# The second LayerNorm's sums of squares: from ScalarE and GpSimd to TensorE

## The chip, the cores and the metric

One Trainium2 chip, eight cores. Each core runs the same program on its own 1024 tokens, and no core waits for another. A run's time is that of the slowest core, in microseconds (us). TensorE does the matmuls, VectorE and ScalarE work on SBUF (the memory beside the engines) and PSUM (where matmuls leave their results), GpSimd (POOL) works on SBUF; SP and POOL also issue the DMAs. Engines run on their own and meet through semaphores.

## The reference, cut to what matters

```
x = x + attention(layernorm(x))           # 32 query heads, summed over 4 per key head
x = x + ffn(layernorm(x))                 # x @ kernel + bias + LoRA (own and shared)

def layernorm(x):                         # over the 4096 features of a token
    m = mean(x); v = var(x)
    return (x - m) / sqrt(v + 1e-5)
```

The second line is where the change lies. Its LayerNorm needs for each token the mean of the squares of 4096 centred values.

## The kernel before

All activations lie feature-major: the partitions hold 128 features, the columns tokens. A core has two halves of 512 tokens (`c` = 0, 1); a half of the second LayerNorm's centred input is 32 tiles of 128 x 512 in bf16, `xc2(c, 0)` to `xc2(c, 31)`. The order of every engine's work is written out by hand, with semaphores between engines: names with `t_` are raised by TensorE, `v_` by VectorE, `a_` by ScalarE, `p_` by POOL, `d_` by DMAs.

*The first part* centres the input, takes its variance and makes keys, values and queries. Its variance comes from `gram(u)`: TensorE multiplies each 128-token block of a tile with itself (line 918), over the 32 feature tiles into one PSUM block, whose diagonal holds the sums of squares; VectorE picks the diagonal with the identity (line 565), and `variance(u)` adds it up over the partitions with a matrix of 1/4096.

*The attention loop* has 64 steps, `t` = 0 to 63 and a last one that finishes. In a step TensorE makes the scores of step `t` (line 1106), transposes the probabilities of step `t-1` (lines 1119 and 1125) and multiplies them with the values (line 1136); VectorE takes the row maximum (715) and copies half of the transposed block (720); ScalarE copies the other half (874), takes the exponential (879), scales the output (861) and copies its transpose into `O_fm` (866). Line 1136 waits for that copy of the step before. Between these TensorE does fill work; from step 58 on that is the output projection.

*The output projection (Wo)* is a list of 66 items: for each half one `("m", c)`, which gives the mean of the new tokens, and 32 `("w", c, ft)`, 8 matmuls each (line 1074). Items 0 to 20 go into the steps from 58 on, three a step, the others follow the loop over six PSUM banks; an item may use a bank again when VectorE has read it (`v_xn`). `wo_work` on VectorE adds the residual (line 699, waits for its DMA) and subtracts the mean (line 703), which gives `xc2(c, ft)`. Half 0's residual tiles `xt0` are eight buffers; SP writes each sum to memory, and loads the next tile into a buffer when it is free again; half 1's (`xt1`) are loaded whole. Behind each item ScalarE squares the tile (`square2`, line 844, into two buffers `sq2`), inside the steps three items late and ahead of the copy into `O_fm`, and POOL adds the squares into `accq2` (lines 515 and 518). POOL's queue holds, between these additions, the loads of `last` and `lbst` and the first `ker` halves, each behind its wait on `t_wo`. `variance2(c)` on TensorE (line 1149) sums `accq2` over the partitions: half 0 after item `("w", 1, 6)`, half 1 behind the first main products of half 1. ScalarE takes the square root (`sd2`, line 890), VectorE the reciprocal (785).

*The FFN* runs over 32 feature blocks `o`, each half 32 main matmuls (`ker_main`, line 1167) and one for LoRA (line 1170). `ker_main(0, 0)` waits for all 64 sums of VectorE; `lora_a(c)` (line 1181) makes the LoRA input, ScalarE copies it (`Ax`, line 899, behind both `sd2`), and line 1170 waits for that. VectorE scales with the reciprocal and adds bias and residual (790, 795).

Of the kernel before, what the change touches and what calls it, by code (L numbers as in the profile page):

```python
# [9 lines left out]
AF = mybir.ActivationFunctionType  # L10
ALU = mybir.AluOpType
# [99 lines left out]
WO_FILL = {}  # L111
# [5 lines left out]
N_WO_FILL = _w  # L117
# [21 lines left out]
def build_nc():  # L139
# [16 lines left out]
    last = din("last", [128, 1024])  # L156
# [94 lines left out]
    with contextlib.ExitStack() as stx:  # L251
        def mk(nm):
            return stx.enter_context(nc.semaphore(nm))
# [16 lines left out]
        d_out0 = [mk(f"d_out0_{i}") for i in range(8)]  # L270

        t_m, t_g, t_v, t_job, t_s, t_tr, t_o = (mk(n) for n in ("t_m", "t_g", "t_v", "t_job", "t_s", "t_tr", "t_o"))
        t_ot, a_on = mk("t_ot"), mk("a_on")
        t_m2, t_wo, t_v2, t_ax, t_y = (mk(n) for n in ("t_m2", "t_wo", "t_v2", "t_ax", "t_y"))

# [93 lines left out]
        def run_gpsimd(e):  # L369
# [137 lines left out]
                    e.dma_start(out=kbuf[o % 5][:, hf * 2048:(hf + 1) * 2048],  # L507
                                in_=ker[o][:, hf * 2048:(hf + 1) * 2048]).then_inc(d_k[o % 5][hf], 16)

            for n in range(64):  # L510
                if n == 32:
                    e.wait_ge(t_v2, 1)
                e.wait_ge(a_sq2, n + 1)
                if n % 32 == 0:
                    ins = e.tensor_copy(accq2[:, :], sq2[n % 2][:, :])
                else:
                    e.wait_ge(p_q2, n)
                    ins = e.tensor_tensor(accq2[:, :], accq2[:, :], sq2[n % 2][:, :], ALU.add)  # L518
                ins.then_inc(p_q2, 1)
                if n == 48:  # L520
                    e.wait_ge(t_wo, 48)
                    e.dma_start(out=A3[:, :, 32:64], in_=last.rearrange("p (kc r) -> p kc r", r=32)).then_inc(d_lc, 16)
                    e.dma_start(out=B_cat[32:64, :], in_=lbst).then_inc(d_lc, 16)
                if n in (52, 56, 60):
                    e.wait_ge(t_wo, n)
                    ker_in((n - 52) // 4)
            e.wait_ge(t_wo, 64)
            ker_in(3)
            e.wait_ge(t_v2, 2)
# [6 lines left out]
        def run_vector(e):  # L536
# [175 lines left out]
            for t in range(65):  # L712
                if t < 64:
                    e.wait_ge(t_s, t + 1)
                    e.tensor_reduce(nmx[:, t % 2:t % 2 + 1], psS[:, :], AX.X, ALU.max, negate=True).then_inc(v_mx, 1)  # L715
                fills(t, 0)
                fills(t, 1)
                if t >= 1:
                    e.wait_ge(t_tr, 2 * t)
                    e.tensor_copy(PT[1][:, :], psTb[:, :]).then_inc(v_cp, 1)  # L720
                if t < 64:
                    e.wait_ge(a_e, t + 1)
                    r = rs[:, t % 2:t % 2 + 1]
                    e.reciprocal(r, sexp[:, t % 2:t % 2 + 1]).then_inc(v_p, 1)
                fills(t, 2)
                if t in WSUM_AT:
                    w = WSUM_AT[t]
                    e.wait_ge(d_ws[w % 2], 16 * (w // 2 + 1))
                    e.tensor_reduce(wsp[:, w * 8:(w + 1) * 8], wsb[w % 2].rearrange("p (ft kc f) -> p kc ft f", ft=2, kc=8),
                                    AX.XY, ALU.add).then_inc(v_ws, 1)  # L730
                    if w == 15:
                        e.wait_ge(v_ws, 16)
                        mine(e.tensor_reduce(wsum, wsp.rearrange("p (w kc) -> p kc w", w=16), AX.X, ALU.add))
                        settle()
                        mine(e.tensor_scalar(wsum, wsum, 1.0 / 4096, None, ALU.mult))
                        settle()
                        mine(e.tensor_copy(wsh, wsum))
                        settle()
                        e.tensor_tensor(wsl, wsum, wsh, ALU.subtract).then_inc(v_ws, 1)
                for i, a in QADD_AT.get(t, []):  # L740
                    n = SL[("q", i, 1)]
                    k = 6 * (i - 1) + a
                    if a < 2:
                        e.wait_ge(d_w[SLOT[n]][a], 16 * ARRIVED[n])
                    else:
                        e.wait_ge(v_qa, k - 1)
                    e.wait_ge(d_q[a % 2], 16 * (k // 2 + 1))
                    dst = ring[SLOT[n]][:, (a % 2) * 2048:(a % 2 + 1) * 2048]
                    e.tensor_tensor(dst, dst, qt_b[a % 2][:, :], ALU.add).then_inc(v_qa, 1)
                for k in LORA_AT.get(t, []):  # L750
                    e.wait_ge(d_lst[k % 2], 16 * (k // 2 + 1))
                    n = k % 16
                    if k == 0:
                        e.wait_ge(d_small, 32)
                    if k == 16:
                        e.wait_ge(v_lo, 1)
                    if n == 0:
                        e.tensor_scalar(lacc[:, :], lst[k % 2][:, :], gate_s[:, 0:1], None, ALU.mult).then_inc(v_l, 1)
                    else:
                        e.wait_ge(v_l, k)  # L760
                        e.scalar_tensor_tensor(lacc[:, :], lst[k % 2][:, :], gate_s[:, n:n + 1], lacc[:, :],
                                               ALU.mult, ALU.add).then_inc(v_l, 1)
                    if n == 15:
                        e.wait_ge(v_l, k + 1)
                        e.tensor_copy(lbf[:, :], lacc[:, :]).then_inc(v_lo, 1)
                    if k == 31:

                        e.wait_ge(v_lo, 2)
                        for i in range(8):
                            e.tensor_scalar(mB[:, i * 128:(i + 1) * 128], idn[:, :], mcol[:, i:i + 1], 4096.0,  # L770
                                            ALU.mult, ALU.mult).then_inc(v_mc, 1)
            for w in range(N_WO_FILL, len(WO)):
                wo_work(w)
                if WO[w] == ("w", 1, 31):

                    e.wait_ge(t_wo, 48)
                    e.memset(B_cat[64:128, :], 0.0).then_inc(v_z, 1)
                    e.memset(Ax[64:128, :], 0.0).then_inc(v_z, 1)

            for o in range(32):  # L780
                for c in (0, 1):
                    if o == 0:
                        e.wait_ge(a_sd2, c + 1)
                        r = rB[:, c * 512:(c + 1) * 512]
                        mine(e.reciprocal(r, r))
                        settle()
                    n = 2 * o + c
                    src = bank(n % 6)
                    e.wait_ge(t_y, n + 1)
                    mine(e.tensor_tensor(src, src, rB[:, c * 512:(c + 1) * 512], ALU.mult))  # L790
                    x = x1(o) if c else xnb[o % 8][:, :]
                    if c == 0:
                        e.wait_ge(d_xn[o % 8], 16 * (o // 8 + 1))
                    settle()
                    e.scalar_tensor_tensor(x, src, bias_s[:, o:o + 1], x, ALU.add, ALU.add).then_inc(v_y, 1)


        def run_scalar(e):
# [34 lines left out]
            v_copy(N_PH1 + 8)  # L833
            v_copy(N_PH1 + 9)

            def square2(n):
                c, ft = divmod(n, 32)
                e.wait_ge(v_c2, n + 1)
                if n == 0:

                    e.wait_ge(d_lo[1], 16)
                if n >= 2:
                    e.wait_ge(p_q2, n - 1)
                e.activation(sq2[n % 2][:, :], xc2(c, ft), AF.Square).then_inc(a_sq2, 1)  # L844

            def fills(t, place):
                for n, _, k1 in FILL.get((t, place), []):
                    if k1 == 32 and JOBS[n][0] == "V":
                        v_copy(n)

                for w in WO_FILL.get((t, place), []):
                    if w >= 3 and WO[w - 3][0] == "w":
                        square2(32 * WO[w - 3][1] + WO[w - 3][2])

            def o_scale(i):

# [32 lines left out]
                e.wait_ge(t_v2, c + 1)  # L889
                e.activation(rB[:, c * 512:(c + 1) * 512], psT[:, :], AF.Sqrt, bias=ceps).then_inc(a_sd2, 1)  # L890

            for w in range(N_WO_FILL - 3, len(WO)):
                if WO[w][0] == "w":
                    square2(32 * WO[w][1] + WO[w][2])
            sd2(0)
            sd2(1)
            for c in (0, 1):
# [4 lines left out]
        def run_tensor(e):  # L902
# [237 lines left out]

            o_turn(63)

            def variance2(c):
                e.wait_ge(p_q2, 32 * c + 32)
                if c == 0:
                    e.wait_ge(v_cp, 64)
                else:
                    e.wait_ge(a_sd2, 1)
                e.matmul(psT[:, :], onesf[:, :], accq2[:, :], start=True, stop=True).then_inc(t_v2, 1)

            for w in range(N_WO_FILL, len(WO)):
                wo_item(w)
                if WO[w] == ("w", 1, 6):
                    variance2(0)

            def ker_main(o, c):
# [26 lines left out]

            ker_main(0, 0)
            lora_a(0)
            ker_main(0, 1)
            variance2(1)
            e.wait_ge(a_ax, 1)
# [97 lines left out]
```

## Time and profile before

| | |
|---|---|
| time, median of three runs | 1523.05 us (1521.1 to 1524.45) |
| the profiled execution | 1524.69 us, of which the span of the slowest core, 3, is 1523.1 |
| spans of cores 0 to 7 | 1500.7, 1516.4, 1507.9, 1523.1, 1501.4, 1515.9, 1503.2, 1518.3 us |
| busy on core 3 | TensorE 1397.0 us (92%), VectorE 733.8 (48%), ScalarE 305.7 (20%), POOL 209.2 (14%) |
| core 3: last attention step with Wo items ends | about 957 us |
| core 3: Wo products end, first FFN product begins | about 1039, 1044.87 us |

The span runs from a core's first to its last instruction. A row of the timeline merges equal instructions (`x8`) and gives in brackets how long the engine sat idle before them and what ended that. Ends of matmuls are modelled, so a row's duration runs a little over the start of the next; the distance between starts is the pace. The granted clock is the share of TensorE's 2.4 GHz that the chip let through; single moments have 1.2 or 2.4 GHz, a stretch gives the mean.

### The profile page before, as it was taken

The page shows a single profiled execution, that of the slowest core. Times are in us where ns is not written, and L with a number is a line of the kernel's source. Part 1 is how long each engine was busy: PE and PEld are TensorE (multiplying, and loading weights), DVE is VectorE, ACT ScalarE, POOL GpSimd, SP SyncE. Part 2 cuts the span into 40 slices and gives each one's busy share as a digit, 9 for nine tenths or more (in the row PEclk, how much of TensorE's full clock was granted, in tenths as well). Part 3 has the DMA queues.
Part 4 walks back from the last instruction along what each step waited for, and adds up shares of the span by engine and source line. Part 5 has one row for each costly group of instructions (what it writes and reads, how often), then busy time and mean ns, then how long its engine had stood idle before and what let it go on. Part 6 is the DMA issues. An engine that isn't in the chain of part 4 may idle for free.

```text
span 1523.1 us, 25006 instructions; the slowest of 8 cores (1500.7 to 1523.1 us)
## 1 busy us (share of the span) xinstructions
PE 1397.0 (92%) x9592; PEld 842.3 (55%) x9592; DVE 733.8 (48%) x772; ACT 305.7 (20%) x471; POOL 209.2 (14%) x286
## 2 busy tenths in 40 slices
PE   2589999999999899989889779998999999999998
PEld 1368579886566476546655445443444444444443
DVE  5666535043556577666667568696222122121121
ACT  0000001110344344434444345332000000000000
POOL 0000100110011111100000004686000000000000
PEclk9799999999999999999999989999999999999999
DMA  8935946792978897877674896848855655655621
GB/s 209 264 110 134 220 90 167 110 218 49 151 115 144 136 151 126 140 164 164 139 159 112 180 201 182 253 161 124 186 116 127 145 116 126 145 118 125 131 63 42
DMA packets 73664, 221.35 MB, mean 145 GB/s; under 512 B 15888, under 2 KB 15888, under 8 KB 67344
## 3 DMA queue, kind: packets, MB, share of 16 engines
q0 software_dynamic: 35264, 117.98, 47.7%
q1 hardware_dynamic: 38288, 101.78, 20.0%
q8 instruction: 82, 1.34, 0.3%
q14 instruction: 30, 0.25, 0.1%
HBM read 312.01 MB, written 25.69 MB: 222 GB/s over the span
## 4 chain that ended last, share of the span: by engine, by line
PE 67%; DMA 14%; DVE 8%; issue 7%; ACT 2%; POOL 0%; SPq 0%; DVEq 0%; ACTq 0%; POOLq 0%
PE psS L1167 20%; PE psF L955 11%; PE psF L1167 9%; PE psS L955 5%; PE psF L969 5%; PE psS L969 4%; PE psO L1136 3%; PE psS L1106 3%; DMA xt<-xres 2%; DMA ring<-wq 2%; DVE stats L715 2%; DMA qt<-wq 2%; DMA ring<-wk 2%; DMA lst<-lbt 2%; DMA lst<-lat 2%
## 5 line engine op out<-in xcount | busy, mean ns | idle before, releaser
L955 PE MATMUL psF<-xc,ring 128*128 128x512 bf16 (+1 forms) x1184 | 264.7, 371 | 4.6 <-DVE xc L558 4.1
L955 PEld LDWEIGHTS psF<-xc,ring 128*128 128x128 bf16 x1184 | 113.2, 99 | 115.6 <-issue 10.2
L1167 PE MATMUL psS<-xc,kbuf 128*128 128x512 bf16 x704 | 157.0, 381 | 6.0 <-DVE xt L699 6.0
L715 DVE TENSOR_REDUCE stats<-psS 128x1 f32<-128x2048 f32 x64 | 146.5, 2288 | 32.5 <-PE psS L1106 32.3
L790 DVE TENSOR_TENSOR psS<-psS,rB 128x512 f32<-128x512 f32 x44 | 30.8, 699 | 251.1 <-PE psS L1170 251.1
L969 PE MATMUL psF<-ring,xc 128*128 128x256 bf16 x1184 | 139.6, 274 | 0.0
L879 ACT ACTIVATE P_tm<-psS,stats 128x2048 bf16<-128x2048 f32 x64 | 125.7, 1964 | 45.7 <-DVE stats L715 44.4
L969 PEld LDWEIGHTS psF<-ring,xc 128*128 128x128 bf16 x1184 | 115.0, 99 | 17.3 <-issue 0.6
L955 PE MATMUL psS<-xc,ring 128*128 128x256 bf16 (+1 forms) x672 | 101.3, 314 | 23.1 <-DVE xc L558 12.7
L1167 PEld LDWEIGHTS psS<-xc,kbuf 128*128 128x128 bf16 x704 | 69.1, 98 | 90.5 <-issue 8.7
L955 PEld LDWEIGHTS psS<-xc,ring 128*128 128x128 bf16 x672 | 68.4, 103 | 54.5 <-issue 26.9
L1167 PE MATMUL psS<-xc_1b,kbuf 128*128 128x512 bf16 x440 | 98.6, 379 | 0.0
L969 PE MATMUL psS<-ring,xc 128*128 128x256 bf16 x864 | 96.3, 273 | 0.0
L518 POOL TENSOR_TENSOR accq<-accq,sq 128x512 f32<-128x512 f32 x62 | 88.8, 1433 | 38.5 <-ACT sq L844 31.6
L874 ACT ACTIVATE PT<-psT 128x1024 bf16<-128x1024 bf16 x64 | 65.5, 1024 | 135.6 <-PE psT L1119 135.6
L969 PEld LDWEIGHTS psS<-ring,xc 128*128 128x128 bf16 x864 | 84.4, 98 | 9.9
L1136 PE MATMUL psO<-V_own,PT 128*128 128x128 bf16 x512 | 41.8, 228 | 51.0 <-ACT O_fm L866 51.0
L507 POOL DMA_DIRECT2D kbuf<-ker x64 | 34.0, 534 | 367.0 <-PE psS L1170 233.1
L1136 PEld LDWEIGHTS psO<-V_own,PT 128*128 128x128 bf16 x512 | 34.0, 102 | 68.8 <-issue 62.2
L1167 PEld LDWEIGHTS psS<-xc_1b,kbuf 128*128 128x128 bf16 x440 | 43.0, 98 | 51.9
L720 DVE COPY PT<-psT 128x1024 bf16<-128x1024 bf16 x64 | 44.0, 687 | 56.3 <-PE psT L1125 56.3
L1167 PE MATMUL psF<-xc,kbuf 128*128 128x512 bf16 x320 | 70.7, 379 | 0.0
(142 smaller groups left out, 1646.1 us busy)
## 6 DMA issues: line engine op xcount, KB each, us to landing
kbuf<-ker POOLq DMA_DIRECT2D x64, 512.0 KB, 8.6
stgA<-xln SPq DMA_DIRECT2D x24, 1024.0 KB, 15.7
qt<-wq POOLq DMA_DIRECT2D x42, 512.0 KB, 9.2
ring<-wk POOLq DMA_DIRECT2D x32, 512.0 KB, 11.6
ring<-wv POOLq DMA_DIRECT2D x32, 512.0 KB, 14.2
ring<-wq POOLq DMA_DIRECT2D x22, 512.0 KB, 10.4
wsb<-wo POOLq DMA_DIRECT2D x16, 512.0 KB, 7.7
lst<-lat SPq DMA_DIRECT2D x16, 512.0 KB, 6.1
```

What stands on the lines that cost most here:

```text
L507: e.dma_start(out=kbuf[o % 5][:, hf * 2048:(hf + 1) * 2048], in_=ker[o][:, hf * 2048:(hf + 1) * 2048]).then_inc(d_k[o % 5][hf], 16)
L518: ins = e.tensor_tensor(accq2[:, :], accq2[:, :], sq2[n % 2][:, :], ALU.add)
L715: e.tensor_reduce(nmx[:, t % 2:t % 2 + 1], psS[:, :], AX.X, ALU.max, negate=True).then_inc(v_mx, 1)
L720: e.tensor_copy(PT[1][:, :], psTb[:, :]).then_inc(v_cp, 1)
L790: mine(e.tensor_tensor(src, src, rB[:, c * 512:(c + 1) * 512], ALU.mult))
L874: e.activation(PT[0][:, :], psTb[:, :], AF.Copy).then_inc(a_cp, 1)
L879: e.activation(P_tm[t % 2][:, :], psS[:, :], AF.Exp, bias=nmx[:, t % 2:t % 2 + 1], accum_out=sexp[:, t % 2:t % 2 + 1]).then_inc(a_e, 1)
L955: ins = e.matmul(dst, ring[w][:, kc * 128:(kc + 1) * 128], x, start=(kc == 0), stop=(kc == 31))
L969: ins = e.matmul(bank(BANK[n])[:, 0:256], xc[:, LN_SLOT[unit], kc, (t % 2) * 128:(t % 2 + 1) * 128], ring[SLOT[s]][:, (kc % 16) * 256:(kc ...
L1106: ins = e.matmul(psS[:, n * 512:(n + 1) * 512], Q_own[h % 2][:, qt * 128:(qt + 1) * 128], k, start=True, stop=True)
L1136: ins = e.matmul(psO[:, 0:128], PT[blk // 8][:, (blk % 8) * 128:(blk % 8 + 1) * 128], V_blk(blk, h * 128, (h + 1) * 128), start=(blk == 0) ...
L1167: e.matmul(bank(n % 6), kbuf[o % 5][:, kc * 128:(kc + 1) * 128], xc2(c, kc), start=(kc == 0), stop=False)
```

## The change

`square2` and all its calls go, and so do POOL's copies and additions. TensorE gets `gram2(c)`: for each of four blocks of 128 tokens, 32 matmuls of a tile's block with itself into `psT`. `gram2(0)` stands after Wo item `("w", 1, 6)`, where `variance2(0)` stood; that moves behind `("w", 1, 10)`. `gram2(1)` stands between `lora_a(0)` and `ker_main(0, 1)`. VectorE gets `diag2(c)`, which picks the diagonals out of `psT` into `accq2`: for half 0 after its work on item `("w", 1, 8)`, for half 1 ahead of the first reciprocal. POOL now goes straight to the loads of `last`, `lbst` and `ker`, with the same waits on `t_wo`.

```diff
--- before.py
+++ after.py
@@ -270,6 +270,7 @@
         d_out0 = [mk(f"d_out0_{i}") for i in range(8)]
 
         t_m, t_g, t_v, t_job, t_s, t_tr, t_o = (mk(n) for n in ("t_m", "t_g", "t_v", "t_job", "t_s", "t_tr", "t_o"))
+        t_g2, v_d2 = mk("t_g2"), mk("v_d2")
         t_ot, a_on = mk("t_ot"), mk("a_on")
         t_m2, t_wo, t_v2, t_ax, t_y = (mk(n) for n in ("t_m2", "t_wo", "t_v2", "t_ax", "t_y"))
 
@@ -507,23 +508,12 @@
                     e.dma_start(out=kbuf[o % 5][:, hf * 2048:(hf + 1) * 2048],
                                 in_=ker[o][:, hf * 2048:(hf + 1) * 2048]).then_inc(d_k[o % 5][hf], 16)
 
-            for n in range(64):
-                if n == 32:
-                    e.wait_ge(t_v2, 1)
-                e.wait_ge(a_sq2, n + 1)
-                if n % 32 == 0:
-                    ins = e.tensor_copy(accq2[:, :], sq2[n % 2][:, :])
-                else:
-                    e.wait_ge(p_q2, n)
-                    ins = e.tensor_tensor(accq2[:, :], accq2[:, :], sq2[n % 2][:, :], ALU.add)
-                ins.then_inc(p_q2, 1)
-                if n == 48:
-                    e.wait_ge(t_wo, 48)
-                    e.dma_start(out=A3[:, :, 32:64], in_=last.rearrange("p (kc r) -> p kc r", r=32)).then_inc(d_lc, 16)
-                    e.dma_start(out=B_cat[32:64, :], in_=lbst).then_inc(d_lc, 16)
-                if n in (52, 56, 60):
-                    e.wait_ge(t_wo, n)
-                    ker_in((n - 52) // 4)
+            e.wait_ge(t_wo, 48)
+            e.dma_start(out=A3[:, :, 32:64], in_=last.rearrange("p (kc r) -> p kc r", r=32)).then_inc(d_lc, 16)
+            e.dma_start(out=B_cat[32:64, :], in_=lbst).then_inc(d_lc, 16)
+            for n in (52, 56, 60):
+                e.wait_ge(t_wo, n)
+                ker_in((n - 52) // 4)
             e.wait_ge(t_wo, 64)
             ker_in(3)
             e.wait_ge(t_v2, 2)
@@ -769,8 +759,17 @@
                         for i in range(8):
                             e.tensor_scalar(mB[:, i * 128:(i + 1) * 128], idn[:, :], mcol[:, i:i + 1], 4096.0,
                                             ALU.mult, ALU.mult).then_inc(v_mc, 1)
+            def diag2(c):
+                e.wait_ge(t_g2, c + 1)
+                if c == 1:
+                    e.wait_ge(t_v2, 1)
+                e.tensor_tensor(accq2.rearrange("p (a t) -> p a t", a=4), psT.rearrange("p (a t) -> p a t", a=4),
+                                idn[:, :].unsqueeze(1).to_broadcast([128, 4, 128]), ALU.mult).then_inc(v_d2, 1)
+
             for w in range(N_WO_FILL, len(WO)):
                 wo_work(w)
+                if WO[w] == ("w", 1, 8):
+                    diag2(0)
                 if WO[w] == ("w", 1, 31):
 
                     e.wait_ge(t_wo, 48)
@@ -780,6 +779,8 @@
             for o in range(32):
                 for c in (0, 1):
                     if o == 0:
+                        if c == 0:
+                            diag2(1)
                         e.wait_ge(a_sd2, c + 1)
                         r = rB[:, c * 512:(c + 1) * 512]
                         mine(e.reciprocal(r, r))
@@ -833,24 +834,10 @@
             v_copy(N_PH1 + 8)
             v_copy(N_PH1 + 9)
 
-            def square2(n):
-                c, ft = divmod(n, 32)
-                e.wait_ge(v_c2, n + 1)
-                if n == 0:
-
-                    e.wait_ge(d_lo[1], 16)
-                if n >= 2:
-                    e.wait_ge(p_q2, n - 1)
-                e.activation(sq2[n % 2][:, :], xc2(c, ft), AF.Square).then_inc(a_sq2, 1)
-
             def fills(t, place):
                 for n, _, k1 in FILL.get((t, place), []):
                     if k1 == 32 and JOBS[n][0] == "V":
                         v_copy(n)
-
-                for w in WO_FILL.get((t, place), []):
-                    if w >= 3 and WO[w - 3][0] == "w":
-                        square2(32 * WO[w - 3][1] + WO[w - 3][2])
 
             def o_scale(i):
 
@@ -889,9 +876,6 @@
                 e.wait_ge(t_v2, c + 1)
                 e.activation(rB[:, c * 512:(c + 1) * 512], psT[:, :], AF.Sqrt, bias=ceps).then_inc(a_sd2, 1)
 
-            for w in range(N_WO_FILL - 3, len(WO)):
-                if WO[w][0] == "w":
-                    square2(32 * WO[w][1] + WO[w][2])
             sd2(0)
             sd2(1)
             for c in (0, 1):
@@ -1140,17 +1124,27 @@
 
             o_turn(63)
 
-            def variance2(c):
-                e.wait_ge(p_q2, 32 * c + 32)
+            def gram2(c):
+                e.wait_ge(v_c2, 32 * c + 32)
                 if c == 0:
                     e.wait_ge(v_cp, 64)
                 else:
                     e.wait_ge(a_sd2, 1)
+                for a in range(0, 512, 128):
+                    for kc in range(32):
+                        x = xc2(c, kc)[:, a:a + 128]
+                        ins = e.matmul(psT[:, a:a + 128], x, x, start=(kc == 0), stop=(kc == 31))
+                ins.then_inc(t_g2, 1)
+
+            def variance2(c):
+                e.wait_ge(v_d2, c + 1)
                 e.matmul(psT[:, :], onesf[:, :], accq2[:, :], start=True, stop=True).then_inc(t_v2, 1)
 
             for w in range(N_WO_FILL, len(WO)):
                 wo_item(w)
                 if WO[w] == ("w", 1, 6):
+                    gram2(0)
+                if WO[w] == ("w", 1, 10):
                     variance2(0)
 
             def ker_main(o, c):
@@ -1183,6 +1177,7 @@
 
             ker_main(0, 0)
             lora_a(0)
+            gram2(1)
             ker_main(0, 1)
             variance2(1)
             e.wait_ge(a_ax, 1)
```

## Rows read from the trace of the kernel before

**Rows 1.** Cores: span and mean granted TensorE clock of each.
```profile
core 3: 1523.1 us, clock 0.975
...
core 5: 1515.9 us, clock 0.975
```

**Rows 2.** Chain that ended last, core 3, 936 to 941: start us, us, what.
```profile
938.43 1.04 ACT sq L844 x2
939.47 0.18 ACT O_fm L866
...
939.79 1.05 PE psO L1136 x16
```

**Rows 3.** TensorE's timeline, core 3: start us, us, what [idle before <- releaser].
```profile
914.09 0.61 PE L1136 MATMUL psO<-V_own,PT 128*128 128x128 bf16 x8 [0.52 <-ACT O_fm L866]
...
948.35 0.61 PE L1136 MATMUL psO<-V_own,PT 128*128 128x128 bf16 x8 [0.52 <-ACT O_fm L866]
```

**Rows 4.** Timeline of VectorE, core 3, in the second half of Wo.
```profile
993.47 0.68 DVE L699 TENSOR_TENSOR xt<-xt,psS 128x512 f32<-128x512 f32 x1
994.26 0.69 DVE L703 TENSOR_TENSOR xc_1a<-xt,mB 128x512 bf16<-128x512 f32 x1
994.87 0.68 DVE L699 TENSOR_TENSOR xt<-xt,psF 128x512 f32<-128x512 f32 x1
...
1003.73 0.68 DVE L699 TENSOR_TENSOR xt<-xt,psS 128x512 f32<-128x512 f32 x1
1004.51 0.97 DVE L703 TENSOR_TENSOR xc_1a<-xt,mB 128x512 bf16<-128x512 f32 x1
1005.41 0.68 DVE L699 TENSOR_TENSOR xt<-xt,psF 128x512 f32<-128x512 f32 x1
```

**Rows 5.** Timeline of GpSimd, core 3, in the same stretch.
```profile
996.96 26.46 POOL L518 TENSOR_TENSOR accq<-accq,sq 128x512 f32<-128x512 f32 x16
...
1031.90 1.11 POOL L507 DMA_DIRECT2D kbuf<-ker  x2
```

**Rows 6.** Timeline of VectorE, core 3, where the second half of Wo begins.
```profile
987.88 0.69 DVE L699 TENSOR_TENSOR xt<-xt,psF 128x512 f32<-128x512 f32 x1 [2.38 <-DMA xt<-xres]
...
990.21 0.69 DVE L699 TENSOR_TENSOR xt<-xt,psS 128x512 f32<-128x512 f32 x1 [0.24 <-DVE mB L686]
```

**Rows 7.** Timeline of TensorE, core 3, from Wo into the FFN.
```profile
991.26 3.62 PE L1074 MATMUL psS<-O_fm,wo_sb 128*128 128x512 bf16 x16
...
994.72 1.02 PE L1149 MATMUL psT<-accq,onesf 128*128 128x512 f32 x2
...
1044.87 8.48 PE L1167 MATMUL psS<-xc,kbuf 128*128 128x512 bf16 x32 [5.97 <-DVE xt L699]
...
1053.29 7.09 PE L1181 MATMUL psO<-xc,A_cat 128*64 128x512 bf16 x32
...
1069.77 0.38 PE L1170 MATMUL psS<-Ax,B_cat 128*128 128x512 bf16 x1 [1.51 <-ACT Ax L899]
```

**Rows 8.** Timeline of TensorE, cores 5 (two rows) and 2 (the last).
```profile
1039.09 7.07 PE L1167 MATMUL psS<-xc,kbuf 128*128 128x512 bf16 x32 [1.96 <-DVE xt L699]
1046.08 7.09 PE L1181 MATMUL psO<-xc,A_cat 128*64 128x512 bf16 x32
...
1031.08 7.07 PE L1167 MATMUL psS<-xc,kbuf 128*128 128x512 bf16 x32 [1.32 <-DVE xt L699]
```

**Rows 9.** Windows, core 3: stretch, length, busy by engine, granted clock, DMA, GB/s.
```profile
1045.00:1053.00 8.00, 8.00 (x32) 3.31 (x31) 6.09 (x4) 3.86 (x5) 7.48 (x9) 0.83 0.98 164
```

**Rows 10.** Line 918, core 3: TensorE's timeline, then the weight loads' duration ns min/median/max.
```profile
243.65 3.74 PE L918 MATMUL psO<-xc 128*128 128x128 bf16 x64
247.23 3.66 PE L969 MATMUL psS<-ring,xc 128*128 128x256 bf16 x32
...
L918 PEld LDWEIGHTS psO<-xc x512: 97/98/98, 37.9 to 370.3; 128*128 128x128 bf16 x171
```

**Rows 11.** Line 565 on core 3: duration ns min/median/max.
```profile
L565 DVE TENSOR_TENSOR accq<-psO,idn x8: 424/425/425, 44.7 to 370.6; 128x256 f32<-128x256 f32 x8
```

## The prediction

> **What bounds the kernel now.** I read the spans of the cores first: core 3 ends last, at 1523.1 us, and the time of a run is that of its slowest core, so the sum is made on core 3; core 5, at 1515.9, is kept beside it [rows 1]. Then the chain of work that ended last, in order of time, around the lines that the change touches. Inside one of the last attention steps it runs through ScalarE: the exponential, then two squares of the second LayerNorm (1.04 us), then the small copy into O_fm, and only then TensorE's next product [rows 2]. TensorE's timeline shows the same from the other side: the product on line 1136 starts after 0.52 us of idle that O_fm's copy ends. I counted five such rows on core 3, from 914.09 to 948.35; the first and the last are quoted [rows 3].
>
> From 957 us to the end of the Wo products TensorE does not wait. Two Wo items take 994.72 - 991.26 = 3.46 us, 1.73 us an item [rows 7]. VectorE works behind it. While GpSimd is between additions an item of VectorE (lines 699 and 703) takes 994.87 - 993.47 = 1.40 us, and line 703 0.69 us; while GpSimd adds without a break [rows 5] it takes 1005.41 - 1003.73 = 1.68 us, and line 703 0.97 us [rows 4]. A late residual tile (line 699 at 987.88 waits for the DMA into xt0) puts VectorE behind, its first item of the second half starts at 990.21 [rows 6], and at 1.68 against 1.73 us it hardly catches up. So TensorE, done with Wo, idles 5.97 us before the first FFN product (line 1167 at 1044.87) [rows 7], and the granted clock of 1045 to 1053 us is 0.83, a stretch of which a part ran at 1.2 GHz and the rest at 2.4 [rows 9]. From there to the end TensorE is the bound; one wait of 1.51 us for ScalarE's Ax is left [rows 7].
>
> **The change, part by part.**
>
> *The products of tiles with themselves (added, on the path).* gram2(c) is 4 x 32 = 128 matmuls of 128 x 128 a half, 256 in all. The first LayerNorm has the same form: 64 of them on line 918 begin at 243.65 and the next line begins at 247.23, so 3.58 us, 55.9 ns each [rows 10]. A half costs 128 x 55.9 = 7.15 us, both 14.30 us. Neither runs beside other TensorE work: the first stands between Wo items 6 and 7 of the second half (where line 1149 now stands at 994.72 [rows 7]), the second between lora_a(0) and the main products of half 1. Nothing makes them wait: v_c2 reaches 32 soon after 987.88, and psT is free by then. The bounds are the pace of the Wo products, 8 x 512 columns in 1.73 us, so 54.1 ns for 128 [rows 7] (13.8 us), and the weight load shown alone, 98 ns [rows 10], if none of it were hidden (25.1 us); I take 55.9, which is the same instruction with the same operands.
>
> The Trainium skill, "TensorE: Matmul & The Clock Gate", section "Back-to-back issue gap", speaks against the change more strongly: in a stream of weight loads and matmuls it gives some 81 ns for each of 128 columns, so an estimate of 20.7 us for both halves in place of 14.30, and 6.4 us more in the end. The rows of line 918 are such a stream and do not show it.
>
> *ScalarE's squares (removed).* In the attention steps they stand ahead of O_fm's copy. Without them the copy moves up by 1.04 us; TensorE's own work reaches line 1136 only 0.52 us earlier, so the whole stall goes and TensorE is late next. Gain 5 x 0.52 = 2.60 us; the bounds are 0 (something else is as late as the squares were) and 2.60. The squares after the steps hide behind TensorE and give nothing.
>
> *GpSimd's additions (removed).* VectorE's item falls to 1.40 us or stays at 1.68. Either way the 7.15 us that gram2(0) inserts let it work off the lag: its first item of the half starts 990.21 against an end of that item on TensorE of 994.72 - 6 x 1.73 = 984.3, a lag of 5.9 us [rows 6, 7]. After that it is late by one item alone, as on core 2, where the same wait is 1.32 us [rows 8]. Gain 5.97 - 1.32 = 4.65 us; bounds 0 and 5.97. With that the short wait also keeps the clock: on core 5, after a wait of 1.96 us, the 32 products take 1046.08 - 1039.09 = 6.99 us, on core 3 1053.29 - 1044.87 = 8.42 [rows 7, 8]. Gain 1.43 us; bounds 0 and 1.43.
>
> *The diagonal on VectorE (added).* The first LayerNorm's takes 0.425 us for 256 columns [rows 11]; for 512 I take 0.7, that of line 699 at the same size [rows 4]. diag2(0) comes after item 8; TensorE asks for it after item 10, two items of 1.73 us later, so it is hidden, and what waits behind it on VectorE is item 9, which TensorE does not wait for. diag2(1) runs beside the 7 us of half 1's main products; behind it stands a reciprocal that is not needed before the first output. Were the cover gone: 0.7 us each. Cost 0.
>
> *The variances, and POOL's queue.* variance2(0) moves four items later, and ScalarE's square root with it; nobody needs it before gram2(1). variance2(1) stays where it was, and so does the 1.51 us wait for Ax behind it. The loads of `last` and lbst and the first ker halves no longer stand behind additions. The first ker load went out at 1031.90 [rows 5] and TensorE wanted it at 1044.87 [rows 7]; earlier gives nothing, and the loads of xt1 are out before. SP's queue gets no new wait; its stores and loads follow VectorE, 2.6 us earlier. Cost 0; were a load late, its lateness.
>
> **The sum** on core 3: 14.30 - 2.60 - 4.65 - 1.43 = +5.62 us. Against the profiled execution, 1524.69 us (span 1523.1 and 1.6 around it), that is 1530.3. That execution is 1.64 us above the median of the runs, 1523.05, so I forecast 1523.05 + 5.6 = 1528.6. Core 5 gets back less: 14.30 - 2.60 - (1.96 - 1.32) = +11.1, so 1515.9 + 11.1 = 1527.0 us of span against 1528.7 for core 3 [rows 1, 8]: core 3 still ends last, though barely.
>
> **Rivals.**
> 1. *The late residual tile does not move up with the rest.* TensorE reuses banks after six items and needs the tile of 987.88 when it begins item 4 of the second half, 994.72 - 3 x 1.73 = 989.5 [rows 6, 7]. VectorE hands it over at 988.6, 0.9 us before. If the DMA lands at the same time while TensorE comes 2.6 us earlier, TensorE waits 1.7 us: 1530.3. Against it: VectorE's pace sets when SP issues the loads, so they move along. 8%.
> 2. *Not slower: the lag is larger where no profiler runs.* The place is the same tile. If it comes over 0.9 us later than in the profile, TensorE is held by its six banks, and VectorE ends Wo up to 6 x 1.68 = 10.1 us behind. The change then gets back 10.1 - 1.32 = 8.8 in place of 4.65, and ends at +1.5 us, 1524.5, no change that shows; from a wait of some 8.5 us on it is within 0.2%. For it: that 0.9 us is a thin margin. Against it: a larger lag would have made the runs longer than the profiled one, and they are not. 10%.
> 3. *The weight loads are not hidden* in the new place (rule of the page above as a mechanism: a load of 98 ns for each product [rows 10] becomes the bound). From (98 - 55.9) x 256 = 10.8 us more: 1539.4. Line 918 speaks against it. 4%.
> 4. *The stall in the steps stays*, because the copy of PT on VectorE is as late as O_fm's was: 2.6 us back, 1531.2. 5%.
> 5. *The change does not give VectorE its lead back*: the wait and the slow clock at 1044.87 stay, 4.65 + 1.43 more: 1534.7. 3%.
>
> **How the numbers follow.** The forecast holds with 66%; its own range, for a core other than 3 ending last and gains a little off, is 1526 to 1531. A measurement can tell about 0.2%, 3.05 us, from no change, so slower begins at 1526.1. Slower: 62% of the forecast's 66, and rivals 1, 3, 4 and 5 with 20, in all 82%. Same: 4% of the forecast and rival 2, 14%. Faster: 4% for what no case here names. The range 1525.0 to 1532.5 holds the forecast and rivals 1 and 4, and leaves out rivals 3 and 5, faster, and part of rival 2, some 16%.
>
> **What would show it.** Right: line 1136 without idle from O_fm in the steps that carry Wo items; the new matmuls at 56 ns, two blocks of 7.15 us; line 703 at 0.69 us throughout; a wait of about 1.3 us before the first FFN product and 32 of those in 7.0 us; and line 1170's wait of 1.5 us unchanged. Wrong: a wait of TensorE between Wo items (rival 1), blocks of 10 us or more (rival 3), or a time below 1526, which would mean that more than 8.7 of the 14.3 us came back.

## The result and the profile after

The changed kernel is slower than the kernel before by a ratio of 1.0051 (95% interval 1.003 to 1.0071), which is 7.8 us of 1522.07. The ratios, here and below, leave out runs in which the cores of a die ran at a lower clock: of the changed kernel these are four of the eight whose plain median is 1554.91 us, and its other runs lie between 1527.06 and 1532.14 us. Compared once more, with more runs, it is 1.0029 (1.0019 to 1.0039), 4.4 us. Its profiled execution took 1527.06 us, with a span of 1525.5 on core 4.

Some cores of the changed kernel, span and mean granted clock (before: [rows 1]):

```profile
core 1: 1524.2 us, clock 0.974
core 2: 1525.3 us, clock 0.976
core 3: 1509.6 us, clock 0.980
core 4: 1525.5 us, clock 0.975
...
core 6: 1525.2 us, clock 0.979
```

The core that ends last is another one. In both profiled executions one core of each pair of neighbours (0 and 1, 2 and 3, ...) ends ahead of the other, by 14.5 to 15.7 us before and by 11.0 to 15.7 after, and which one it is changes from execution to execution. So core 4 of after is set against core 3 of before: each is the late core of its pair and the last of all.

TensorE's timeline of core 4, after (start, us, instruction, in brackets the idle before it and what ended it; line 1120 is before's 1136, 1074 its 1090, 1161 its 1167, 1175 its 1181, 1164 its 1170; 1136 is now the Gram product, a tile's block times itself):

```profile
903.90 0.61 PE L1120 MATMUL psO<-V_oth,PT 128*128 128x128 bf16 x8 [0.65 <-DVE PT L710]
...
919.23 0.61 PE L1120 MATMUL psO<-V_own,PT 128*128 128x128 bf16 x8
...
927.11 0.61 PE L1120 MATMUL psO<-V_own,PT 128*128 128x128 bf16 x8
...
951.68 0.22 PE L1074 MATMUL psO<-idn,On 128*128 128x128 bf16 x1 [0.72 <-ACT On L848]
...
989.03 7.31 PE L1136 MATMUL psT<-xc 128*128 128x128 bf16 x128
...
1041.51 7.07 PE L1161 MATMUL psS<-xc,kbuf 128*128 128x512 bf16 x32 [1.15 <-DVE xt L689]
1048.51 7.09 PE L1175 MATMUL psO<-xc,A_cat 128*64 128x512 bf16 x32
1055.54 0.84 PE L1136 MATMUL psT<-xc_1a 128*128 128x128 bf16 x12
...
1062.91 2.54 PE L1161 MATMUL psS<-xc_1a,kbuf 128*128 128x512 bf16 x11
...
1072.14 0.38 PE L1164 MATMUL psS<-Ax,B_cat 128*128 128x512 bf16 x1 [1.51 <-ACT Ax L883]
```

The reader is to see: no idle before line 1120 that the copy into O_fm ends (the 0.65 us at 903.90 are for VectorE's copy of PT), and steps of 927.11 - 919.23 = 7.88 us; the Gram block of half 0 at 989.03, without a wait; the wait before the first FFN product at 1.15 us where [rows 7] has 5.97, the 32 products behind it in 1048.51 - 1041.51 = 7.00 us where it has 8.42; the second block from 1055.54 to 1062.91 (7.37 us to the first product behind it that the trace has; it has eleven of that row's twelve, [rows 7] has 2.76 us for them and this row 2.54, so the block is some 7.15); and line 1164 with the 1.51 us for Ax that it had before. Three more rows of before, from the same view of core 3, give the starts that are needed to compare by stretches:

```profile
905.97 0.61 PE L1136 MATMUL psO<-V_oth,PT 128*128 128x128 bf16 x8 [2.44 <-DVE PT L720]
...
922.65 0.61 PE L1136 MATMUL psO<-V_own,PT 128*128 128x128 bf16 x8 [0.52 <-ACT O_fm L866]
...
957.37 0.22 PE L1090 MATMUL psO<-idn,On 128*128 128x128 bf16 x1 [0.72 <-ACT On L861]
```

| stretch (start, before / after) | before, core 3 | after, core 4 | difference | forecast |
|---|---|---|---|---|
| 905.97 / 903.90, to the last transpose at 957.37 / 951.68 | 51.40 | 47.78 | -3.62 | -2.60 |
| to the place of gram2(0), 994.72 / 989.03 | 37.35 | 37.35 | 0.00 | 0 |
| to the first FFN product, 1044.87 / 1041.51 | 50.15 | 52.48 | +2.33 | +2.50 |
| to lora_a(0), 1053.29 / 1048.51 | 8.42 | 7.00 | -1.42 | -1.43 |
| to the first LoRA product, 1069.77 / 1072.14 | 16.48 | 23.63 | +7.15 | +7.15 |
| to the end of the span, 1523.1 / 1525.5 | 453.3 | 453.4 | 0.0 | 0 |
| sum | | | +4.4 | +5.6 |

The spans differ by 2.4 us only, since core 4 comes to the first of these places 2.07 us earlier than core 3 did. That lies ahead of the first square in a step (912.62 us on core 3); most of it is the wait for VectorE's copy of PT at that place, 2.44 us before and 0.65 after.

VectorE's timeline of the same core (line 689 is before's 699, 693 its 703, 676 its 686, TensorE's 1058 its 1074):

```profile
978.76 0.69 DVE L689 TENSOR_TENSOR xt<-xt,psF 128x512 f32<-128x512 f32 x1 [7.15 <-DMA xt<-xres]
...
983.04 0.69 DVE L689 TENSOR_TENSOR xt<-xt,psS 128x512 f32<-128x512 f32 x1 [0.24 <-DVE mB L676]
...
992.25 0.69 DVE L693 TENSOR_TENSOR xc_1a<-xt,mB 128x512 bf16<-128x512 f32 x1
998.17 0.69 DVE L689 TENSOR_TENSOR xt<-xt,psS 128x512 f32<-128x512 f32 x1 [5.23 <-PE psS L1058]
...
1040.47 0.69 DVE L689 TENSOR_TENSOR xt<-xt,psS 128x512 f32<-128x512 f32 x1 [0.24 <-PE psS L1058]
```

The late residual tile is there again: 7.15 us of waiting for xt0 at 978.76, where VectorE of core 3 before had, ahead of the 2.38 us of [rows 6],

```profile
984.02 0.69 DVE L699 TENSOR_TENSOR xt<-xt,psF 128x512 f32<-128x512 f32 x1 [5.57 <-DMA xt<-xres]
```

VectorE's first item of half 1 starts at 983.04, 4.4 us behind TensorE's end of that item (989.03 - 6 x 1.73 = 978.65; 5.9 us by the same count before). This lag is worked off differently: VectorE finishes item 6 at 992.9, then waits 5.23 us for TensorE, which is busy with the Gram block, and from there on follows TensorE to the last item (1040.47, 0.24 us behind a product).

### The profile page after: what moved, and what is told of

Read it like the earlier page. It is cut to its first block, busy times and chain, and to the rows that moved or that the text cites. A ratio compares the mean times of both kernels' runs of the same rounds, so it can differ in the third digit from the quotient of the medians.

```text
span 1525.5 us, 25028 instructions; the slowest of 8 cores (1509.6 to 1525.5 us)
## 1 busy us (share of the span) xinstructions
PE 1401.1 (92%) x9733; PEld 856.6 (56%) x9848; DVE 721.3 (47%) x774; ACT 267.2 (18%) x407; POOL 119.0 (8%) x222
## 4 chain that ended last, share of the span: by engine, by line
PE 79%; DMA 8%; DVE 7%; issue 5%; ACT 1%; SPq 0%; DVEq 0%; POOL 0%; ACTq 0%; POOLq 0%
PE psS L1161 20%; PE psF L939 12%; PE psF L1161 9%; PE psF L953 6%; PE psS L953 6%; PE psS L939 5%; PE psF L1058 4%; PE psS L1058 3%; PE psO L1120 3%; PE psS L1090 3%; DVE stats L705 2%; DMA lst<-lbt 2%; DMA lst<-lat 2%; PE psO L902 2%; DMA ring<-wk 2%
## 5 line engine op out<-in xcount | busy, mean ns | idle before, releaser
L791 DVE TENSOR_TENSOR psF<-psF,rB 128x512 f32<-128x512 f32 x20 | 14.0, 699 | 111.4 <-PE psF L1164 111.4
```

## The experiments

Theory A is the prediction's: the Gram products cost 14.3 us on the path; ScalarE's squares had held each step, and VectorE's lag with its slow clock had cost the late cores some 6 us, which come back. Each run was compared with the kernel before, on the same chip.

**no_sums**: the changed kernel without the Gram products.

```diff
-                e.wait_ge(t_g2, c + 1)
-                e.tensor_tensor(accq2..., psT..., idn..., ALU.mult).then_inc(v_d2, 1)
+                e.memset(accq2[:, :], 32.0).then_inc(v_d2, 1)
...
-                    gram2(0)
-            gram2(1)
```

> The changed kernel without its 256 Gram matmuls; VectorE fills accq2 with a constant in place of the diagonals, so the second LayerNorm's sums of squares are left out. Theory A (the Gram products lie on the path at 7.15 us each, and VectorE clears its lag at 1.40 us an item even without the pause that the first Gram block gives it): 14.3 us below the changed kernel's fast runs (1528.9), so about 1514.6, and some 8 us below the kernel before; the wait before the first FFN product stays at 1.2 us. Rival (it is the pause that clears the lag): the wait is 5 to 6 us and the clock drops behind it, 14.3 - 6 = 8 us below the changed kernel, about 1521. Rival (the Gram products hide part of their time): less than 12 us below the changed kernel with a wait of 1.2 us.

Measured: 0.995 (0.9932 to 0.9969) of the kernel before. TensorE's timeline of core 0, a late core of this execution (line 1072: last transpose):

```profile
952.02 0.22 PE L1072 MATMUL psO<-idn,On 128*128 128x128 bf16 x1 [0.72 <-ACT On L846]
...
1034.71 7.07 PE L1161 MATMUL psS<-xc,kbuf 128*128 128x512 bf16 x31 [1.15 <-DVE xt L689]
...
1058.18 0.38 PE L1164 MATMUL psS<-Ax,B_cat 128*128 128x512 bf16 x1 [1.51 <-ACT Ax L881]
```

From the last transpose to the first LoRA product 1058.18 - 952.02 = 106.16 us, in the changed kernel 1072.14 - 951.68 = 120.46: the two blocks cost 14.30 us, nothing of it hidden. The wait is 1.15 us although the pause for VectorE is gone, so 1.40 us an item is enough to clear the lag, which here was 3.5 us at the first item of half 1 (counted as above). The 5.9 us of before would, by an estimate from these paces, take 5.9 / (1.73 - 1.40), some 18 of the 32 items.

**pool_adds**: the changed kernel with GpSimd's additions back, on a scratch buffer.

```diff
+            for n in range(64):
+                e.wait_ge(v_c2, n + 1)
+                e.tensor_tensor(rB[:, 512:1024], rB[:, 512:1024], rB[:, 512:1024], ALU.add).then_inc(p_q2, 1)
...
```

> The changed kernel with 64 additions of 128x512 back on GpSimd, each when VectorE has its tile (it adds a scratch buffer to itself). Theory A (the pause of the first Gram block suffices to clear VectorE's lag): line 703 takes 0.97 us again where GpSimd adds, an item 1.68 us, but the wait before the first FFN product is between 1.2 and 2 us at full clock; the time is that of the changed kernel within 1 us. Rival (VectorE's lead needs GpSimd silent): the wait is 5 to 6 us with a slow clock behind it, 5 to 6 us above the changed kernel.

Measured: 1.0033 (1.0017 to 1.0049), the changed kernel within what can be told. VectorE's timeline of core 4, then GpSimd's, then TensorE's (line 695 adds the residual, 699 subtracts the mean, 1169 is the first FFN product):

```profile
989.41 0.68 DVE L695 TENSOR_TENSOR xt<-xt,psF 128x512 f32<-128x512 f32 x1
990.19 1.09 DVE L699 TENSOR_TENSOR xc_1a<-xt,mB 128x512 bf16<-128x512 f32 x1
991.20 0.68 DVE L695 TENSOR_TENSOR xt<-xt,psF 128x512 f32<-128x512 f32 x1
...
998.56 0.69 DVE L695 TENSOR_TENSOR xt<-xt,psS 128x512 f32<-128x512 f32 x1 [1.91 <-PE psS L1066]
```

```profile
989.69 1.04 POOL L515 TENSOR_TENSOR rB<-rB 128x512 f32<-128x512 f32 x1 [0.75 <-DVE xc_1a L699]
```

```profile
1041.90 7.07 PE L1169 MATMUL psS<-xc,kbuf 128*128 128x512 bf16 x32 [1.15 <-DVE xt L695]
```

The subtraction takes 1.09 us where an addition runs and 0.69 where none does; line 695 keeps its 0.68. Yet VectorE is again ahead of TensorE after the Gram block (998.56, a wait of 1.91 us for it), and the first FFN product waits 1.15 us. The lag at the first item of half 1 was 5.3 us on this core. So either of the two clears a lag, GpSimd's silence or the pause; I had sized the item at 1.68 us, here it is 991.20 - 989.41 = 1.79. The Trainium skill ("SBUF — State Buffer", section "Who interferes with whom") says that a VectorE instruction with two SBUF inputs contends with a GpSimd instruction that reads SBUF, and that one with at most one SBUF input, outside the two-port modes, does not contend with GpSimd. The rows agree: 699 has two and starts at 990.19 under the addition that runs from 989.69 to 990.73, 695 has one input in PSUM.

**act_squares**: the changed kernel with ScalarE's squares in their old places.

```diff
+                for w in WO_FILL.get((t, place), []):
+                    if w >= 3 and WO[w - 3][0] == "w":
+                        square2(32 * WO[w - 3][1] + WO[w - 3][2])
...
```

> The changed kernel with ScalarE's 64 squares back in their old places, ahead of the copy into O_fm in the steps; nothing reads them. Theory A: five steps of 8.57 us in place of 7.88, the idle of 0.52 us from O_fm's copy is back in the rows, so 3.4 us above the changed kernel; all else as in the changed kernel. Rival (the step's stall was the additions' doing, through VectorE): steps of 7.9 us and no difference.

Measured: 1.0055 (1.0034 to 1.0076); against the changed kernel's 1.0029 and 1.0051 that alone would not tell. TensorE's timeline of core 4 does (line 1136: product with the values, 1177: first FFN product):

```profile
912.53 0.61 PE L1136 MATMUL psO<-V_own,PT 128*128 128x128 bf16 x8 [0.52 <-ACT O_fm L866]
...
921.09 0.61 PE L1136 MATMUL psO<-V_own,PT 128*128 128x128 bf16 x8 [0.52 <-ACT O_fm L866]
...
1045.41 7.07 PE L1177 MATMUL psS<-xc,kbuf 128*128 128x512 bf16 x32 [1.15 <-DVE xt L690]
```

A step is 921.09 - 912.53 = 8.56 us again, 0.68 more than without squares, and the row gives 0.52 us of idle. From line 1136 at 904.42 to the last transpose at 955.57, the stretch of the table's first row, it is 51.15 us, where the changed kernel has 47.78. GpSimd is silent here, so these 3.4 us are the squares' alone.

**late_squares**: the kernel before, with the squares behind the copy into O_fm.

```diff
                 if t >= 2:
                     o_copy(t - 2)
+                for place in range(3):
+                    ... square2(...)
```

> The kernel before with one edit: in the attention steps ScalarE does the squares behind the copy into O_fm, not ahead of it. Theory A: steps of 7.9 us, no idle from O_fm's copy; the wait of 5.9 us and the slow clock before the FFN stay on the cores that had them; 3.4 us below the kernel before. Rival (the squares are then late for what follows them, the scaled output On): steps stay at 8.5 us and the time is that of before.

Measured: 0.998 (0.9965 to 0.9995), 3.0 us. Core 3, TensorE:

```profile
910.41 0.61 PE L1136 MATMUL psO<-V_oth,PT 128*128 128x128 bf16 x8 [0.70 <-DVE PT L720]
...
956.72 0.61 PE L1136 MATMUL psO<-V_own,PT 128*128 128x128 bf16 x8
957.55 0.61 PE L1136 MATMUL psO<-V_oth,PT 128*128 128x128 bf16 x8 [0.23 <-DVE PT L720]
958.88 0.22 PE L1090 MATMUL psO<-idn,On 128*128 128x128 bf16 x1 [0.72 <-ACT On L857]
...
1046.14 9.84 PE L1167 MATMUL psS<-xc,kbuf 128*128 128x512 bf16 x32 [5.73 <-DVE xt L699]
1055.91 7.09 PE L1181 MATMUL psO<-xc,A_cat 128*64 128x512 bf16 x32
```

From 910.41 to the last transpose 48.47 us (before 51.40), so 2.9 us, 0.7 less than the 3.6 of the changed kernel. Of that, VectorE's copy of PT costs 0.38 us in the last step, beside an addition: 957.55 - 956.72 = 0.83 us between the two halves of line 1136, where the changed kernel has 0.45 (949.90 and 950.35). Two shorter delays, at 926.32 and 952.37, make up the rest. The lag stays, 5.73 us, and the 32 products behind it take longer in this execution, 1055.91 - 1046.14 = 9.77 us.

**held_back**: the kernel before, with GpSimd silent in half 1 of Wo, and the sums of half 1 made under the FFN. The cut below shows ScalarE's and TensorE's part; GpSimd's loop is split in two, with its loads between, and two of SP's loads wait for the later variance.

```diff
             sd2(0)
+            e.wait_ge(v_c2, 64)
+            for ft in range(32):
+                square2(32 + ft)
+                if ft in (11, 23):
+                    ... # the copy into Ax
             sd2(1)
...
-            variance2(1)                      # behind ker_main(0, 1)
+                    if (o, c) == (2, 0):
+                        variance2(1)
```

> The kernel before (no Gram products), with GpSimd silent while VectorE works on half 1's Wo items: half 1's squares and additions begin when VectorE has made all its tiles, variance2(1) moves behind the main products of block 2 half 0 and ScalarE's Ax copies go between the squares; variance2(0) stands four items later. Theory A (the lag of 5.9 us comes from a late residual tile that VectorE cannot make up while GpSimd adds): the wait before the first FFN product is 1.3 us at full clock on all cores, and the wait for Ax is gone; from the last attention transpose to the first LoRA product 104.8 us on all cores (before: 112.4 on core 3, 106.3 on core 0), so 7.6 us below the kernel before on the cores that end last. Rival (VectorE stays behind without additions too): the wait stays at 5 to 6 us, and only the 1.5 us of Ax are won. Rival (the additions now fall under the FFN and hold TensorE, through bank reuse): a wait of TensorE on line 1167 for VectorE's outputs, and no gain.

Measured: 0.9965 (0.9948 to 0.9982), 5.3 us faster than before. Core 0, TensorE (1100: last transpose, 1177: first FFN product, 1180: first LoRA product):

```profile
953.42 0.22 PE L1100 MATMUL psO<-idn,On 128*128 128x128 bf16 x1 [0.72 <-ACT On L867]
...
1036.11 7.07 PE L1177 MATMUL psS<-xc,kbuf 128*128 128x512 bf16 x31 [1.15 <-DVE xt L705]
...
1057.05 0.38 PE L1180 MATMUL psS<-Ax,B_cat 128*128 128x512 bf16 x1
```

The stretch is 103.63 us on all eight cores (before 112.40 on core 3): the wait is 1.15 us, the one for Ax is gone, and variance2(1) has left the stretch, which I had forgotten in the 104.8. It is paid behind the stretch, which takes 454.2 us to the end in place of 453.3, so the trace gives 8.8 - 0.9 = 7.9 us on such a core, the upper end of the interval of the runs. TensorE waits for no output of VectorE behind it. On core 4 VectorE began half 1 5.2 us late, and the wait there is 1.15 us too: GpSimd's silence alone clears such a lag, without a pause.

**both**: held_back and late_squares together.

> held_back with the squares of the steps behind O_fm's copy as in late_squares. Theory A: the two gains add, 7.6 and 2.9 us, so 10.5 us below the kernel before and some 16 us below the changed kernel. Rival (the gains overlap, since an earlier end of the steps only makes the residual tile later): no more than 8 us below the kernel before.

Measured: 0.9941 (0.992 to 0.9961), 9.0 us faster than before. Core 3, TensorE:

```profile
907.05 0.61 PE L1146 MATMUL psO<-V_oth,PT 128*128 128x128 bf16 x8 [0.39 <-DVE PT L726]
...
955.51 0.22 PE L1100 MATMUL psO<-idn,On 128*128 128x128 bf16 x1 [0.72 <-ACT On L863]
...
1038.20 7.07 PE L1177 MATMUL psS<-xc,kbuf 128*128 128x512 bf16 x32 [1.15 <-DVE xt L705]
...
1059.14 0.38 PE L1180 MATMUL psS<-Ax,B_cat 128*128 128x512 bf16 x1
```

48.46 us to the last transpose and 103.63 behind it: the two gains add. It beats both kernels, and makes no Gram products.

**tile_first**: the kernel before; SP issues the first four loads of xt1 behind the last xt0 loads.

```diff
-                if n == 24:
+                if n == 27:
                     e.wait_ge(t_o, 64)
...
-                if n == 28:
+                if n == 30:
```

> The kernel before with SP's order changed alone: the first two loads of xt1 (2 MB) are issued three items later and the next two two items later, behind the last xt0 loads. Theory A (VectorE falls behind because the last residual tiles queue behind those 2 MB): the tile of item 31 is there some 7 us earlier, the wait before the first FFN product falls from 5.9 to about 1.3 us at full clock on the cores that had it; from the last attention transpose to the first LoRA product 106.3 us on every core, 6 us below the kernel before on the cores that end last. Rival (the DMA engines are full, and the lateness only moves to the xt1 tiles): VectorE waits for xt1 at the first item of half 1, and the wait stays at 4 to 6 us.

Measured: 0.9943 (0.9905 to 0.998). Core 1, TensorE (lines as before):

```profile
953.84 0.22 PE L1090 MATMUL psO<-idn,On 128*128 128x128 bf16 x1 [0.72 <-ACT On L861]
...
1036.68 7.07 PE L1167 MATMUL psS<-xc,kbuf 128*128 128x512 bf16 x32 [1.31 <-DVE xt L699]
...
1060.16 0.38 PE L1170 MATMUL psS<-Ax,B_cat 128*128 128x512 bf16 x1 [1.51 <-ACT Ax L899]
```

106.3 us between the transpose and the LoRA product on every core, within 0.2 us; the wait is 1.31 us, and VectorE's waits for xt0 are at most 1.1 us. So the lag came from the order of DMA issues: the last residual tiles lay behind 2 MB of xt1. GpSimd still adds in this run. Its additions are not what makes the lag, which is there without them (no_sums); they kept VectorE from working it off.

**clock_filler**: the kernel before, with 24 products that nobody reads while TensorE waits for VectorE.

```diff
+            for i in range(24):
+                e.matmul(psO[:, :], idn[:, :], xc2(0, i), start=True, stop=True)
```

> The kernel before with 24 matmuls of 128x512 behind the last Wo item on TensorE (some 5.2 us, nothing reads their result), so that TensorE is not idle while it waits for VectorE. Theory A (the slow first 32 FFN products come from the idle alone): on the cores with the 5.9 us wait the first FFN product starts at the same point, the 32 products take 7.0 us in place of 8.4, and the first FFN stretch ends 1.4 us earlier; on cores without that wait the start is some 4 us later. Rival (the clock falls for another reason at that place): 8.4 us as before.

Measured: 0.9992 (0.9981 to 1.0004). Core 3, TensorE (1157: the filler, 1170: FFN, 1184: lora_a):

```profile
1038.77 5.34 PE L1157 MATMUL psO<-xc,idn 128*128 128x512 bf16 x24
1044.99 7.07 PE L1170 MATMUL psS<-xc,kbuf 128*128 128x512 bf16 x32 [0.88 <-DVE xt L699]
1051.99 7.09 PE L1184 MATMUL psO<-xc,A_cat 128*64 128x512 bf16 x32
```

The 32 products take 1051.99 - 1044.99 = 7.00 us, where [rows 7] has 8.42; the granted clock from 1045 to 1052 us is 1.00, which is 2.4 GHz. With the idle filled and the start of the products where it was, the slow clock is gone: the 1.42 us term is shown by itself. The time does not fall, since cores without the long wait pay for the filler: on core 7, which ends last here, the stretch from the last transpose to the first LoRA product is 110.03 us, where a core of before without that wait has 106.33.

**after_again**: the changed kernel, unchanged.

> The changed kernel itself once more. Its trace gives +4.5 us against the kernel before on a core that had the 5.9 us wait, and +10 to +11 on one that had not. Theory A: 1.003 to 1.004 of the kernel before, since in most executions the core that ends last is one with the wait. Rival (the change costs more where no profiler runs): 1.005 or more again.

Measured: 1.0029 (1.0019 to 1.0039). TensorE on core 1 of this execution (line 1058: Wo products):

```profile
985.30 3.61 PE L1058 MATMUL psF<-O_fm,wo_sb 128*128 128x512 bf16 x16 [0.76 <-DVE xt L689]
```

Here the late tile held TensorE through its banks, on one core of eight: 0.76 us by the bracket, 0.9 by the stretch from the last transpose to the first LoRA product, 121.37 us on this core and 120.45 on the others.

## Why the prediction came out, and where it missed

- *The Gram products* were sized right: 7.15 us a half, 14.30 together, on the path (no_sums). The Trainium skill's 81 ns for a matmul of 128 columns in a stream of weight loads and matmuls ("TensorE: Matmul & The Clock Gate", section "Back-to-back issue gap") does not hold here: the difference of 14.30 us over 256 matmuls is 55.9 ns.
- *The squares in the steps* is the term that was mis-sized: forecast 2.60 us, measured 3.62. I took the 0.52 us in the brackets for the stall. That idle begins at the modelled end of the matmuls before; the distance between starts is 8.56 us against 7.88, so 0.68 to 0.69 us a step, 3.4 in five steps. act_squares shows that the squares are the cause of these 3.4. The rest, 0.2 us, is the last step's, where VectorE's copy of PT came late behind a line 703 of 1.03 us (954.26 on core 3) in place of 0.69; that is GpSimd's part, and the forecast had nothing for it.
- *VectorE's lag and the clock* came back as forecast, 4.82 us for 4.65 and 1.42 for 1.43. That the pause alone would do, and a faster VectorE alone too, are both shown (pool_adds; no_sums and held_back). What made the lag, two loads ahead of the last residual tiles, the prediction did not name (tile_first). The wait left is 1.15 us and not the 1.32 of [rows 8], since that one still had line 703 at 0.97, so that the last line 699 started late.
- *Core 3 ends last* did not hold: which core of a pair is late changes. That the gain differs by core did: on a core without the lag the stretch from transpose to LoRA product goes from 106.33 to 120.46 us.
- *Rival 1*, the late tile that holds TensorE, was seen once, 0.9 us of the 1.7 that I gave it. Rivals 3 to 5 are excluded by the rows above. Rival 2 is not supported: with larger lags before, the change would have shown as none, and the two comparisons give +4.4 and +7.8 us.
- *The size*: the trace gives +4.4 us for the late cores, the second comparison 4.4, the first 7.8 with an interval from 4.6, which overlaps that of the second. The runs do not settle whether the first has more, and why. That the middle of the five runs in the first ratio, 1528.95 us, lies so near the forecast 1528.6 is partly luck, with one term 1.0 us too small. And a time below 1526, named as a sign of being wrong, would have meant more than 1523.05 + 14.30 - 1526 = 11.3 us back; the 8.7 there is what the forecast itself gets back. The lag before differs between late cores (5.97 on core 3, 1.96 on core 5), so a comparison may catch more cores that had little to get back; that was not measured.

## What to carry to other kernels

When a stage moves onto the engine that bounds the kernel, its whole price is paid there, as the 14.30 us were here; what it gives back should be bought alone first. Here the order of ScalarE's instructions in a step, of a few DMA issues, or of GpSimd's additions each gave back a part without a new product on TensorE. And a stall is read from the distance between starts of like instructions, not from the idle in brackets.

## What the runs showed of the hardware that I had not expected

- One core of each pair of neighbours ends ahead of the other in every execution that enters the ratios, by 3 to 25 us, in nine of ten pairs by 9 to 21, and which one changes. In the profiles the difference lies ahead of the last attention transpose (941.0 to 957.4 us in that of before) and, as VectorE's lag, between it and the first LoRA product (106.3 to 112.5); from there to the end all cores of before take 453.3 to 453.4 us. Why one core of a pair is late stays open.
- The slow clock behind an idle of 4.5 to 6.0 us cost between 1.4 us (8.42 us for the 32 products on core 3 of before, where 7.0 is full speed) and 2.8 us (9.77 on core 3 of late_squares), at the same place of nearly the same program; there the granted clock was 0.50 from 1046.2 to 1051 us, and on core 3 of before 0.65 from 1045 to 1049. Behind waits of 1.15 to 1.96 us the products took 7.0 us.
